# A convolution, attention and expert block on eight cores: waits, transfers and softmax buffers placed anew, dummy matmuls in front, three of v's nine taps on VectorE

## The chip, the cores and the metric

One Trainium2 chip, all 8 cores. Every core runs the same program on one image of 128 channels by 256 pixels; the weights go to all of them. Nothing is exchanged between the cores. The metric is the device time of the slowest core in microseconds (us).

## The reference, cut to what matters

```python
x = x + conv_attention(group_norm(x))        # per image, channels x pixels
t = tokens(x)
t = t + local_and_window_attention(layer_norm(t))
t = t + experts(layer_norm(t))

# conv_attention: channel layernorm, then for each of q, k, v a 1x1 conv and a depthwise 3x3 conv
q, k, v = (dwconv3x3(conv1x1(fm, w1), w_dw) ...)
q = softmax(q, axis=-1) * scale ; k = softmax(k, axis=-2)
out = q @ (k^T v) ; out = silu(out) ; out = conv1x1(out, w_out)

# attention: 16 window tokens attend to chunks of 15, each token to its window token and 17 neighbours
# experts: logits = x @ gate_W + gate_b; the softmax's two largest are kept for each token
for e in range(8):
    h = gelu(x @ W1[e] + b1[e])              # 128 -> 512
    out += weight[:, e] * (h @ W2[e] + b2[e])  # 512 -> 128
```

## The kernel before, in words

The program is one list of instructions for each engine, written by hand, with counting semaphores between them. An engine runs its list in order, so an instruction that waits holds all that stands behind it. There is no planner: the place of a line in its list is the order of the work.

**Loads.** SyncE's queue takes X (the image), `taps_w` (q's and k's 1x1 weights and taps), `attn_w`, then eight expert blocks of 514.5 KB (L375 to L379). ScalarE's queue takes `conv_w` (v's weights, its taps, the gains and biases), `con` (masks) and three small rows (L664 to L669).

**Head and convolutions, L404 to L451.** VectorE takes the statistics of X (L877, L879); two one-column matmuls average them by group (L406, L407), VectorE makes `gspread` (L882) and a third matmul (L411) gives the variance. The transposes of q's and k's 1x1 weights (L409, L412) stand on TensorE around it. ScalarE makes the group's 1/sqrt and with it `scaled_center` (L687 to L692); L416 centres the image, L419 gives the channel variance, L422 to L424 are the 1x1 convs. q's and v's depthwise convs are matmuls of a shifted image with a diagonal weight (`depthwise`, L427, nine taps, L432); GpSimd makes the diagonals (L817), ScalarE copies the image's side columns (L702, L703). k's nine taps are formed on VectorE (`key_tap`, L899).

**Conv attention, L441 to L477.** Softmax of q over heads (L925 to L937, exp on ScalarE L710), exp of k (L712), transposes, context matmul L460, `lin` L471, silu L721 between two table loads, output conv L476 and L477. `local_bias` (L463) adds the bias row of the neighbours' values, four 128-column tiles.

**Attention, L479 to L580.** Layernorm (rstd2, L674 and L676), projections, scores in 15 blocks of 16 queries by 32 keys, softmaxes on VectorE and ScalarE in two halves (`local_max`, `local_sum`, `local_divide`, L972 to L989), the window tokens (L532 to L540, exp L763, L1018), local outputs L552, and the projections into banks 5 and 6.

**Experts, L583 to L658.** float32 products are made from three passes of fp32r matmuls: high by high, low by high, high by low. So each of the 16 weight halves (`w_split`, 128x512) is rounded by ScalarE (`high_weights`, L678, L683) and its remainder is made by GpSimd (`low_weights`, L822, L826). The list of GpSimd has 14 of these, then the gate's arithmetic (L835 to L850), then the last two, then six additions of weighted expert outputs (L860). ScalarE makes 13 high halves before the gelus and the other three behind the last gelu of experts 2, 3 and 4 (L791). The activations are split too: a gelu into `hid` (L788), a rounding on VectorE (`high_tiles`, L1045) or as a second gelu on ScalarE (L790), the remainder on VectorE (`low_tiles`, L1054). `hidden(e)` (L584) and `output(e-1)` (L608) take turns on TensorE, 12 matmuls each.

The gate: logits matmul L635, top two and index on VectorE (L1069 to L1092), tanh on ScalarE (L796), then GpSimd (L835 to L845) and VectorE (L1096, L1100, L1102) in turns; the result is transposed (L651), copied, written to memory (L383) and read back for all partitions in four transfers (`share`, L386). `weigh(e)` (L1056) multiplies an expert's output with its share. On VectorE these stand behind fixed `low_tiles` calls (`WEIGHED_AFTER`), the first behind the first piece of expert 4.

## Time and profile before

| | |
|---|---|
| time, median of 3 runs | 86.31 us (85.95 to 86.69) |
| the profiled execution: time, span of its slowest core | 86.34 us, 84.6 us (core 3) |
| spans of the eight cores | 82.7, 84.0, 84.3, 84.6, 84.0, 83.1, 83.8, 82.5 us |
| busy, core 3 | PE 64.6, VectorE 49.0, ScalarE 46.5, GpSimd 37.4 us |
| chain that ended last | PE 63%, ScalarE 11%, VectorE 10%, DMA 8%, issue 3% |
| input transfers | 5.4 MB, all landed some 22 us into the span |

The span runs from a core's first to its last instruction. The profile's page divides it into 40 slices with the busy share of each engine and the TensorE clock that was granted. "Chain" is the chain of waits: followed back from the last instruction to what released each step. DVE is VectorE, ACT ScalarE, POOL GpSimd; PEld is the weight load of a matmul. A float32 matmul shows as x2, since it runs in two passes.

### The profile page before, as it was taken

To read this page: it belongs to the slowest core of one execution; us is meant where nothing else is said; L and a number is where in the kernel's file an instruction comes from. 1 tells how busy PE (TensorE), PEld (TensorE's weight loads), DVE (VectorE), ACT (ScalarE), POOL (GpSimd) and SP (SyncE) were. 2 spreads that over 40 slices of the span, in tenths; PEclk is the share of its full clock that TensorE was granted. 3 is DMA by queue.
4 is the path that set the end of the run, shared out by engine and by line. 5 is a ranking of instruction groups with operands and counts; after the bars stand their busy time and mean duration, and the time that the engine had idled before them with its cause. 6 is when DMAs were issued, how large, how long until landed. Compare 5 with 4: busy or idle time off the path is not lost.

```text
span 84.6 us, 1727 instructions; the slowest of 8 cores (82.5 to 84.6 us)
## 1 busy us (share of the span) xinstructions
PE 64.6 (76%) x623; PEld 56.7 (67%) x623; DVE 49.0 (58%) x122; ACT 46.5 (55%) x109; POOL 37.4 (44%) x54
## 2 busy tenths in 40 slices
PE   0043579999998979999689579900699999999740
PEld 0043257999985756897476379900699999999630
DVE  2951024896872056847670769300764579999960
ACT  4100527891483707755994968890006999669100
POOL 4913992699965000003595500008710148876200
PEclk9999999999999999999999999997556999888888
DMA  0969999997000000000000000000000763000001
GB/s 11 192 171 268 286 306 333 325 335 286 31 8 0 0 0 0 4 8 0 4 8 0 0 0 0 8 0 0 0 0 4 114 254 128 8 4 0 0 0 62
DMA packets 2780, 6.67 MB, mean 79 GB/s; under 512 B 450, under 2 KB 979, under 8 KB 2772
## 3 DMA queue, kind: packets, MB, share of 16 engines
q1 hardware_dynamic: 2336, 6.01, 22.7%
q10 hardware_dynamic: 436, 0.56, 2.8%
q8 instruction: 5, 0.08, 0.4%
q14 instruction: 3, 0.02, 0.1%
HBM read 6.43 MB, written 0.14 MB: 78 GB/s over the span
## 4 chain that ended last, share of the span: by engine, by line
PE 63%; ACT 11%; DVE 10%; DMA 8%; issue 3%; POOL 2%; SPq 0%; DVEq 0%; ACTq 0%
PE bank L608 15%; PE bank L584 11%; PE bank L432 9%; DMA taps_w<-in_taps 8%; DVE hid_split_lo L1054 3%; DVE prod_y L1061 2%; DVE hs_split_lo L1034 2%; ACT L715 2%; POOL w_split_lo L826 1%; ACT hid L788 1%; PE bank L416 1%; PE bank L419 1%; PE bank L502 1%; PE bank L464 1%; ACT w_split_hi L683 1%
## 5 line engine op out<-in xcount | busy, mean ns | idle before, releaser
L826 POOL TENSOR_TENSOR w_split_lo<-expert,w_split_hi 128x512 fp32r<-128x512 f32 x16 | 20.6, 1303 | 34.5 <-ACT w_split_hi L683 34.4
L788 ACT ACTIVATE hid<-bank,expert 128x256 f32<-128x256 f32 x32 | 13.8, 477 | 9.8 <-PE bank L584 9.6
L608 PE MATMUL bank<-hid_split_hi,w_split_hi 128*128 128x256 f32 x32 | 10.2, 319 | 5.3 <-DVE hid_split_lo L1054 5.3
L1054 DVE TENSOR_TENSOR hid_split_lo<-hid,hid_split_hi 128x512 fp32r<-128x512 f32 (+1 forms) x19 | 12.4, 671 | 0.8 <-ACT hid_split_hi L790 0.6
L608 PEld LDWEIGHTS bank<-hid_split_hi,w_split_hi 128*128 128x128 f32 x32 | 6.9, 217 | 5.7 <-issue 5.6
L584 PE MATMUL bank<-hs_split_hi,w_split_hi 128*128 128x256 f32 x32 | 9.8, 308 | 0.8 <-DVE hs_split_hi L1031 0.8
L608 PE MATMUL bank<-hid_split_lo,w_split_hi 128*128 128x256 f32 x32 | 10.0, 314 | 0.0
L608 PE MATMUL bank<-hid_split_hi,w_split_lo 128*128 128x256 f32 x32 | 9.8, 307 | 0.0
L584 PE MATMUL bank<-hs_split_lo,w_split_hi 128*128 128x256 f32 x32 | 9.3, 301 | 0.7 <-DVE hs_split_lo L1034 0.7
L683 ACT ACTIVATE w_split_hi<-expert 128x512 fp32r<-128x512 f32 x16 | 9.5, 626 | 0.0
L584 PE MATMUL bank<-hs_split_hi,w_split_lo 128*128 128x256 f32 x32 | 9.5, 299 | 0.0
L584 PEld LDWEIGHTS bank<-hs_split_hi,w_split_hi 128*128 128x128 f32 x32 | 6.8, 214 | 1.1 <-issue 1.1
L608 PEld LDWEIGHTS bank<-hid_split_lo,w_split_hi 128*128 128x128 f32 x32 | 7.0, 219 | 0.2
L584 PEld LDWEIGHTS bank<-hs_split_lo,w_split_hi 128*128 128x128 f32 x32 | 6.6, 210 | 0.9 <-DVE hs_split_lo L1034 0.9
L608 PEld LDWEIGHTS bank<-hid_split_hi,w_split_lo 128*128 128x128 f32 x32 | 7.0, 219 | 0.0
L584 PEld LDWEIGHTS bank<-hs_split_hi,w_split_lo 128*128 128x128 f32 x32 | 6.8, 213 | 0.0
L790 ACT ACTIVATE hid_split_hi<-bank,expert 128x256 fp32r<-128x256 f32 x14 | 6.8, 483 | 0.0
L1045 DVE CAST hid_split_hi<-hid 128x512 fp32r<-128x512 f32 (+1 forms) x11 | 5.2, 475 | 2.5 <-ACT hid L788 2.5
L860 POOL TENSOR_TENSOR X<-X,prod_y 128x256 f32<-128x256 f32 x6 | 5.5, 917 | 1.6 <-DVE prod_y L1061 1.0
L432 PEld LDWEIGHTS bank<-diag,q_side 128*128 128x128 f32 x36 | 5.5, 240 | 0.2
L432 PE MATMUL bank<-diag,q_side 128*128 128x128 f32 x36 | 5.3, 320 | 0.0
L406 PE MATMUL bank<-mv,off_group 128*128 128x1 f32 x2 | 0.6, 348 | 5.0 <-DVE mv L879 5.0
(233 smaller groups left out, 137.7 us busy)
## 6 DMA issues: line engine op xcount, KB each, us to landing
expert<-in_expert SPq DMA_DIRECT2D x8, 514.5 KB, 12.2
share<-comb_rows SPq DMA_DIRECT2D x4, 256.0 KB, 5.0
con<-in_const ACTq DMA_DIRECT2D x1, 342.0 KB, 6.8
attn_w<-in_attn SPq DMA_DIRECT2D x1, 324.0 KB, 7.9
conv_w<-in_conv ACTq DMA_DIRECT2D x1, 199.0 KB, 3.4
taps_w<-in_taps SPq DMA_DIRECT2D x1, 137.0 KB, 6.4
X<-in_x SPq DMA_DIRECT2D x1, 128.0 KB, 3.2
out<-X SPq DMA_DIRECT2D x1, 128.0 KB, 1.7
```

The lines of the kernel that those rows point to most:

```text
L432: t = mm(tile(out, half), neighbours(sides[x], x, y, half), tile(diag[m], 3 * n + y), start=(n == 0 and half == 0 and y == 0), stop=(n == ...
L584: return mm(P[f], tile(w_split[e][0][a], f), hs_split[b][:, :], start=(a, b) == PASSES[0], stop=(a, b) == PASSES[-1])
L608: t = mm(P[FT + e % Y_BANKS], tile(w_split[e][1][a], f), hid_split[e % 2][b][:, f * PIX:(f + 1) * PIX], start=(f == 0 and (a, b) == PASSES ...
L683: S(w_split[e][layer][0][:, :], raw_weight(e, layer), ACT.Copy).then_inc(w_hi, 1)
L715: nc.scalar.preload_act_table_set("silu_and_others")
L788: S(hid[e % 2][:, pixel], P[f], ACT.Gelu, bias=b1(e, f)).then_inc(gelu_done, 1)
L790: S(hid_split[e % 2][0][:, pixel], P[f], ACT.Gelu, bias=b1(e, f)).then_inc(gelu_hi, 1)
L826: G.tensor_tensor(w_split[e][layer][1][:, :], raw_weight(e, layer), w_split[e][layer][0][:, :].bitcast(F32), ALU.subtract).then_inc(w_read ...
L860: G.tensor_tensor(X2[:, :], X2[:, :], prod_y[e % Y_BANKS][:, :], ALU.add).then_inc(added, 1)
L1034: V.tensor_tensor(hs_split[1][:, :], hs[:, :], hs_split[0][:, :].bitcast(F32), ALU.subtract).then_inc(hs_lo, 1)
L1045: V.tensor_copy(hid_split[e % 2][0][:, part], hid[e % 2][:, part]).then_inc(hid_hi, 1)
L1054: V.tensor_tensor(low, hid[e % 2][:, part], high.bitcast(F32), ALU.subtract).then_inc(hid_lo, 1)
```

## The change

- **Transfers**: `taps_w` goes to the front of ScalarE's queue, `conv_w` to the second place of SyncE's; `attn_w` and `con` stand behind expert 1.
- **Dummies**: 16 matmuls of 256 columns on zeros (`keep_clock`) ahead of the first real one, then 2, 4 and 3 in the waits that follow. L411 now stands ahead of the first transpose.
- **GpSimd's head**: it makes `off_group` and `center` in place of VectorE, and zeroes the pads only after `xs`; two instead of three diagonals for v.
- **v's taps**: six taps stay on TensorE; the right column's three are formed on VectorE (`value_tap`) and added with one matmul per tile against the identity.
- **Softmaxes in PSUM**: q's exp and the two local exps are written where the scores stand, the window exp too, and VectorE divides from there. `hs` is made in PSUM (`hs_scaled`), so that the remainder's subtraction reads PSUM; the copy to `hs` comes last. The copy of `folded` goes from VectorE to ScalarE.
- **Order**: bias tiles spread, `center * X1` (L491) and the window mask (L535) moved, the window's value product (L532) ahead of the neighbours' (L526), the transpose of `pw` ahead of the shift of the first half.
- **Weight halves**: ScalarE makes all 16 high halves ahead of the gelus. GpSimd makes the low halves 0 to 10, waits for `aqs_ready`, makes the other five, and only then has the gate; none is left behind the gate.

```diff
@@ sync
-            sp.dma_start(taps_w[:, :], taps_d).then_inc(taps_in, 16)
-            sp.dma_start(attn_w[:, :], attn_d).then_inc(attn_in, 16)
+            sp.dma_start(conv_w[:, :], conv_d).then_inc(conv_in, 16)
             for e in range(NE):
+                if e == 2:
+                    sp.dma_start(attn_w[:, :], attn_d).then_inc(attn_in, 16)
+                    sp.dma_start(con[:, :], const_d).then_inc(const_in, 16)
@@ tensor
+            def keep_clock(i, count):
+                for _ in range(count):
+                    mm(P[i], idle[:, 0:C], idle[:, :], start=True, stop=True)
+            pe.wait_ge(idle_set, 1)
+            keep_clock(7, 16)
...
             mm(bank[1][:, 0:1], group, mv[:, 0:1], start=True, stop=True).then_inc(gmean_ready, 1)
+            keep_clock(7, 2)
+            pe.wait_ge(gspread_done, 1)
+            mm(bank[2][:, 0:1], group, gspread[:, :], start=True, stop=True).then_inc(gvar_ready, 1)
+            keep_clock(7, 4)
             pe.wait_ge(taps_in, 16)
             transpose(bank[3][:, 0:C], taps_w[:, 0:C], ident)
-            pe.wait_ge(gspread_done, 1)
-            mm(bank[2][:, 0:1], group, gspread[:, :], start=True, stop=True).then_inc(gvar_ready, 1)
...
             mm(P[4], scaled_center[:, :], xs[:, :], start=True, stop=True).then_inc(centered, 1)
+            keep_clock(7, 3)
...
-            for n in range(3):
+            for n in range(2):
                 pe.wait_ge(diag_made, 3 + n + 1)
                 pe.wait_ge(v_side_ready, n + 1)
-                if n == 2:
-                    pe.wait_ge(ek_ready, 1)
-                    turn(bank[4], ek, TILES).then_inc(ekT_ready, 1)
-                t = depthwise(1, P[2], v_side, n)
+                depthwise(1, P[2], v_side, n)
+            pe.wait_ge(ek_ready, 1)
+            turn(bank[4], ek, TILES).then_inc(ekT_ready, 1)
+            pe.wait_ge(vt_part, 3)
+            for k in range(TILES):
+                t = mm(tile(P[2], k), tile(v_part, k), ident, start=False, stop=True, skip_group_check=True)
...
-            for g in range(NG):
-                local_bias(g)
+            local_bias(0)
             pe.wait_ge(silu_ready, 1)
             mm(P[3], conv_out_c, silu[:, :], start=False, stop=True).then_inc(centered, 1)
             mm(P[7], conv_out_wt, silu[:, :], start=True, stop=True).then_inc(conv_done, 1)
+            local_bias(1)
+            local_bias(2)
...
@@ scalar
+            high_weights(0, 1)
             side_copies(q_side, q_side_ready)
-            high_weights(0, 1)
+            high_weights(1, 2)
             side_copies(v_side, v_side_ready)
-            high_weights(1, 7)
+            high_weights(2, 9)
+            act.wait_ge(fold_made, 1)
+            S(folded[:, :], P[3], ACT.Copy).then_inc(fold_copied, 1)
             act.wait_ge(qd_ready, 1)
-            S(qT[:, :], qT[:, :], ACT.Exp).then_inc(eq_ready, 1)
+            S(P[0], P[0], ACT.Exp).then_inc(eq_ready, 1)
...
+            high_weights(9, 10)
             act.wait_ge(ekT_ready, 1)
             S(ekT[:, :], P[4], ACT.Copy).then_inc(ekT_copied, 1)
-            nc.scalar.preload_act_table_set("silu_and_others")
             act.wait_ge(vT_ready, 1)
             S(vT[:, :], P[2], ACT.Copy).then_inc(vT_copied, 1)
-            high_weights(7, 8)
+            nc.scalar.preload_act_table_set("silu_and_others")
+            high_weights(10, 11)
...
             nc.scalar.preload_act_table_set("natural_log_exp_and_others")
+            high_weights(11, 13)
... # high_weights(13, 14), (14, 15), (15, 16) in place of (8, 9) to (12, 13)
-                    if e in (2, 3, 4) and f == FT - 1:
-                        high_weights(2 * NE - 5 + e, 2 * NE - 4 + e)
@@ gpsimd
-            low_weights(2, 2 * NE - 2)
+            low_weights(2, 11)
+            pool.wait_ge(aqs_ready, 1)
+            low_weights(11, 2 * NE)
... # the gate's arithmetic
-            low_weights(2 * NE - 2, 2 * NE)
@@ vector
+            def value_tap(y):
+                w = v_taps[:, 3 * y + 2:3 * y + 3]
+                src = v_side[2][:, 2 + y * HW:2 + y * HW + PIX]
+                if y == 0:
+                    dve.wait_ge(v_side_ready, 3)
+                    V.tensor_scalar(P[7], src, w, None, ALU.mult).then_inc(vt_part, 1)
+                else:
+                    dve.wait_ge(vt_part, y)
+                    V.scalar_tensor_tensor(v_part[:, :] if y == 2 else P[7], src, w, P[7], ALU.mult, ALU.add).then_inc(vt_part, 1)
+            value_tap(0)
+            value_tap(1)
             dve.wait_ge(eq_ready, 1)
-            V.tensor_reduce(qsum[:, :], heads(qT[:, :]), AX.X, ALU.add).then_inc(q_norm, 1)
+            V.tensor_reduce(qsum[:, :], heads(P[0]), AX.X, ALU.add).then_inc(q_norm, 1)
             dve.wait_ge(q_norm, 1)
             V.reciprocal(qrec[:, :], qsum[:, :]).then_inc(q_norm, 1)
+            value_tap(2)
...
-            V.tensor_tensor(hs[:, :], P[6], rstd3[:, :], ALU.mult).then_inc(hs_ready, 1)
-            dve.wait_ge(hs_ready, 1)
-            V.tensor_tensor(hs_split[1][:, :], hs[:, :], hs_split[0][:, :].bitcast(F32), ALU.subtract).then_inc(hs_lo, 1)
+            V.tensor_tensor(P[6], P[6], rstd3[:, :], ALU.mult).then_inc(hs_scaled, 1)
+            dve.wait_ge(hs_hi, 1)
+            dve.wait_ge(hs_scaled, 1)
+            V.tensor_tensor(hs_split[1][:, :], P[6], hs_split[0][:, :].bitcast(F32), ALU.subtract).then_inc(hs_lo, 1)
+            V.tensor_copy(hs[:, :], P[6]).then_inc(hs_ready, 1)
```

## Rows read from the trace of the kernel before

**Rows 1.** The chain of waits in order of time: start us, us, what.
```profile
1.23 6.44 DMA taps_w<-in_taps
9.58 1.21 PE bank L416 x2
13.38 0.85 PE bank L423 x2
15.09 5.13 PE bank L432 x36
20.66 2.68 PE bank L432 x24
28.14 1.08 PE bank L464 x8
29.23 0.64 PE bank L476 x2
66.86 1.41 PE bank L584 x12
79.52 1.88 PE bank L608 x12
```

**Rows 2.** Timeline, head: start us, us, engine, line, operation [idle before <-releaser].
```profile
5.68 0.22 DVE L882 SCALAR_TENSOR_TENSOR gspread<-bank,mv 128x1 f32<-128x1 f32 x1 [0.83 <-PE bank L406]
7.97 0.42 PE L411 MATMUL bank<-gspread,group 128*128 128x1 f32 x2
13.58 0.43 DVE L894 TENSOR_TENSOR q_side<-bank,rstd 128x256 f32<-128x256 f32 x1 [1.86 <-ACT rstd L676]
```

**Rows 3.** Timeline of the conv attention, same columns.
```profile
17.75 1.65 ACT L683 ACTIVATE w_split_hi<-expert 128x512 fp32r<-128x512 f32 x3
19.18 0.42 DVE L923 TENSOR_TENSOR k<-bank,k_acc 128x256 f32<-128x256 f32 x1
21.37 0.42 ACT L710 ACTIVATE qT<-qT 128x256 f32<-128x256 f32 x1 [1.96 <-DVE qT L929]
22.56 0.94 DVE L937 TENSOR_TENSOR qn<-qT,qrec 128x256 f32<-128x256 f32 x1
25.73 0.71 PE L460 MATMUL bank<-vT,ekT 128*128 128x128 f32 x4 [0.18 <-ACT vT L717]
31.57 0.47 ACT L674 ACTIVATE rstd<-bank,eps 128x256 f32<-128x256 f32 x1 [2.13 <-PE bank L480]
```

**Rows 4.** Timeline of the attention and the step into the experts, same columns.
```profile
39.63 1.43 DVE L989 TENSOR_TENSOR sl<-sl,lrec 128x224 f32<-128x224 f32 x1
47.77 1.33 DVE L1034 TENSOR_TENSOR hs_split_lo<-hs,hs_split_hi 128x256 fp32r<-128x256 f32 x1
```

**Rows 5.** Timeline of the experts, same columns.
```profile
52.77 0.18 DVE L1091 TENSOR_TENSOR gate_eq<-gate_order,con 128x32 f32<-128x32 uint32 x1
57.17 1.26 POOL L826 TENSOR_TENSOR w_split_lo<-expert,w_split_hi 128x512 fp32r<-128x512 f32 x1 [8.34 <-ACT w_split_hi L683]
59.98 0.55 PE L608 MATMUL bank<-hid_split_hi,w_split_hi 128*128 128x256 f32 x1 [4.78 <-DVE hid_split_lo L1054]
61.40 0.33 POOL L849 TENSOR_TENSOR gate_comb<-gate_hot,gate_share 128x16 f32<-128x16 f32 x1 [0.28 <-DVE gate_share L1102]
64.20 1.76 SPq L386 DMA_DIRECT2D share<-comb_rows  x4
69.53 0.48 DVE L1061 SCALAR_TENSOR_TENSOR prod_y<-bank,expert,share 128x256 f32<-128x256 f32 x1
```

**Rows 6.** Stretches of core 3, busy (x) of PE to POOL; then PEclk, DMA, GB/s.
```profile
62.00:63.00 1.00, 1.00 (x7) 0.96 (x5) 0.51 (x2) 0.00 (x0) 0.00 (x0) 0.50 0.00 0
76.00:77.00 1.00, 1.00 (x10) 1.00 (x9) 1.00 (x3) 0.67 (x2) 0.18 (x1) 0.81 0.03 8
```

**Rows 7.** A stretch of core 0, same columns.
```profile
41.00:43.00 2.00, 2.00 (x6) 1.57 (x6) 0.53 (x3) 1.16 (x5) 1.71 (x2) 0.59 0.00 0
```

**Rows 8.** Transfers of `share` (L386) on core 3.
```profile
DMA to landing us min/median/max: 4.2/5.0/5.7
```

More of the change, by code:

```diff
@@ L488, in _ @@
                 mm(bank[7][:, k * C:(k + 1) * C], ones[0:1, :], bv[:, :], start=(k == 0), stop=False, skip_group_check=True)
[L490 to L491 removed]
+            local_bias(3)
             pe.wait_ge(ak_ready, 1)
@@ L869, in _ @@
             V.memset(mean, 1.0 / C).then_inc(filled, 1)
-            dve.wait_ge(ident_made, 1)
-            V.tensor_scalar(center, ident, 1.0 / C, None, ALU.subtract).then_inc(center_made, 1)
-            dve.wait_ge(group_made, 1)
-            V.tensor_tensor(off_group, ident, group, ALU.subtract).then_inc(off_made, 1)
+            V.memset(idle[:, :].bitcast(F32), 0.0).then_inc(idle_set, 1)
             dve.wait_ge(x_in, 16)
@@ L979, in local_sum @@
                 dve.wait_ge(pl_exp, half + 1)
-                V.tensor_reduce(lsum[:, first:last], local_weights(half), AX.X, ALU.add).then_inc(pl_sum, 1)
+                V.tensor_reduce(lsum[:, first:last], local_scores(half), AX.X, ALU.add).then_inc(pl_sum, 1)
             def local_reciprocal(half):
```

78 lines of the change are left out of this document (40 added, 38 removed).

## The prediction, made before the changed kernel ran

> **What bounds the kernel now.** I read the chain of waits first. TensorE holds most of it, but its pieces are of four kinds. The first is a transfer: `taps_w` takes 6.44 us to land, until 7.67 us, and the first transpose waits for it [rows 1]. The second is TensorE at half its rate: the 128x256 matmul L423 takes 0.85 us and L416 takes 1.21, where the same shape takes 0.64 at L476, with its start-up; the 36 tap matmuls of q take 143 ns each, the 24 of v 112 [rows 1]. The page prints a granted clock of 1.00 there, yet these durations are those of the lower of the two levels, 1.2 against 2.4 GHz; the engine had hardly worked before. The third is the alternation of short steps between engines, from the softmaxes to the third layernorm. The fourth is in the experts: I read the timeline around the one long gap. From 55.2 to 59.98 us TensorE waits 4.78 us for a remainder on VectorE, and GpSimd starts weight remainder 13 only at 57.17, after 8.34 us of waiting for ScalarE's rounding [rows 5]. That rounding stands behind the gelus of expert 2. GpSimd's gate arithmetic stands behind the remainder; VectorE's reciprocal waits for it; and VectorE's `low_tiles(1)` wait behind the reciprocal. So one weight half that is not needed until expert 6 stops TensorE. Afterwards TensorE runs at a granted 0.50 until 65 us [rows 6].
>
> After 69.5 us VectorE is the bound: from the first `weigh` at 69.53 to TensorE's end at 81.40 it is 11.9 us [rows 1, 5], with VectorE busy for the whole of 76 to 77 us [rows 6]. The clock granted there, 0.81, hence matters little.
>
> **Head: −3.8 to q's taps.** `gspread` ends at 5.90, L411 begins at 7.97 because it stands behind the transpose [rows 2]. Now it stands ahead. 16 dummies take at most twice the 117 ns of a 256-column fp32r pass [rows 1], 3.8 us, and begin at about 1.6, so they may reach past 5.0, where the group means start; that costs between 0 and 0.4, I take 0.2. The two dummies behind the means end with `gspread`, or 0.1 later: L411 at 6.3, −1.7. The four and three further dummies lie in the time that ScalarE needs for `scaled_center` and the square; past that they could cost 0.2. Is the clock up by then? No row shows dummies. The bounds are no gain, and every matmul at the full rate. I take the full rate from L416 on, since 16 dummies keep the engine busy where it was idle. L416 and L419 then give 0.57 each, and the three 1x1 convs 0.42 each [rows 1]: TensorE is done with them at 15.09 − 1.7 − 1.14 − 1.27 = 11.0. `q_side` starts at 13.58 − 2.84 = 10.74 and ends at 11.2 [rows 2]. So L432 starts at 11.2 instead of 15.09, and with 36 x 112 ns ends at 15.2 instead of 20.2. `conv_w` moves behind X and loses its lead; it is wanted at 7.9 and has less ahead of it than `taps_w` had, so nothing. `attn_w` and `con` go behind two experts: with 2.2 MB of 5.4 MB by then, they land at about half of the 22 us, ahead of 15 us; nothing. GpSimd zeroes pads from 6.6 to 8.7 and has the diagonals in time; `off_group` and `center` on it take the place of idle time.
>
> **Conv attention: −5.7 in all at the context matmul.** VectorE forms k behind the 1x1 convs: k ends at 19.60 [rows 3], 4.5 behind 15.09. Three image writes of 0.4 now stand ahead of it, more than TensorE's 11.0 allows, so 16.0. Three passes of 0.36 give `qd` at 17.1. ScalarE has become the later one: from rstd at 10.65 it has nine roundings of 0.55 [rows 3], four side copies of 0.33 and `folded`, 0.38: 17.3. Before, it stood idle 1.96 us ahead of the exp at 21.37 [rows 3]. So the exp comes 4.1 earlier. Behind it: sum, reciprocal, third v tap and divide; the divide reads PSUM, where other passes take 0.43 while GpSimd works [rows 2] against its 0.94 [rows 3]. The third tap ends at 18.9, 4 matmuls 0.45, copy of v 0.4, and the context matmul starts at about 20.0 in place of 25.73 [rows 3]: −5.7. This contains 12 tap matmuls less and the table load behind v's copy. The two other taps lie in VectorE's wait for the exp. The table load and the rounding (1.3 + 0.55) fit behind v's copy up to silu, with 0.1 to spare.
>
> **To silu and rstd2: −0.65.** L476 waited behind four bias tiles, 1.08 us; three go, silu limits the gain to 0.7. Two of them, 0.54, now stand ahead of the variance matmul, in the wait for the square, and may show by 0.05. ScalarE's two roundings (1.1) fit into its 2.13 us of waiting [rows 3].
>
> **Attention: 0.** Three moves. L491 leaves the place ahead of the window scores, which wait for `ak` anyway. The neighbours' product goes behind the window product; it then stands ahead of the window scores and costs at most 0.3. The second divide, 1.43 us beside GpSimd, should take 0.43 from PSUM [rows 4], but the local outputs wait for ScalarE's copy of the transposed weights, which has the same list ahead of it less one rounding: −0.1. Bounds −0.4 and +0.4.
>
> **Into the experts: −0.65.** The remainder of `hs` takes 1.33 beside GpSimd [rows 4], and 0.43 from PSUM; of the 0.9, TensorE's six matmuls hide 0.25. The later copy to `hs` hides beside the remaining passes.
>
> **Experts: −6.6.** All roundings come early, so GpSimd's list is empty by the time of the gate: the last remainder is made at the layernorm. Its arithmetic, with VectorE's two reciprocals, took from 58.43 to 61.73 [rows 5]; its input is there at 52.95 [rows 5], so it ends at 56.3, in times of before. TensorE goes on at 55.2, needs 1.1 for nine passes, and then transposes at 56.4. `share` was issued 2.3 behind the transposed gate, now at 58.7; the first lands 4.2 later [rows 8]: 62.9. TensorE meanwhile does output(1)'s rest, hidden(3), output(2): hidden(4) starts at 59.7 (1.41 per block of twelve [rows 1]), and the first `weigh` follows 2.7 behind that start, as 69.53 followed 66.86 [rows 1, 5]: 62.4. So the transfer becomes the later one by 0.5, and `weigh` comes at 62.9, 6.6 earlier. This holds 4.78 of the gap and 2.3 of the half rate behind it, less the 0.5. From there I leave the 11.9 us: two remainders beside VectorE's work go, but the six additions begin earlier and lie beside the same passes. 0 to −0.5.
>
> **The sum.** −5.7 − 0.65 − 0 − 0.65 − 6.6 = −13.6 against the span of 84.6, so 71.0. The profiled execution took 86.34, 1.74 more than its span: 72.7. It lies 0.03 from the median of the runs. Other cores had their taps earlier and gain less there, but their spans were up to 2.1 shorter; I take the cores to come out alike.
>
> **Rivals.**
> *The clock falls earlier* (0.15). The page shows 0.81 late [rows 6] and, on core 0, 0.59 from 41 to 43 us [rows 7], after a stretch of small matmuls. If 0.81 held from the conv attention on, some 15 us of matmuls on the path up to the experts and 8 from there to the first `weigh` take 23% more, 5.3, less the 0.5 in which the transfer was late: 77.5; a half-rate stretch of 3 us on every core adds 1.5: 74.2. For it: the engine gets no pause now. Against it: 0.81 comes some 20 us into the experts, none in the equally dense 15 to 40 us. The Trainium skill (TensorE: Matmul & The Clock Gate, "Seeing it yourself") says that once three cores of a die run dense matmuls the whole die is taken to 13/16 of the clock and held there. The trace agrees with the level, 0.81 [rows 6]; by that rule, applied from the conv attention on, the time would be the 77.5 above.
> *The dummies do not bring the clock up* (0.1). Then the head gives 1.7 alone: the 1x1 convs end 2.4 later and q's taps take 1.1 more; VectorE's k follows, +3 at the context: 75.7.
> *The gate becomes the bound* (0.1). The shares land by the longest time, 5.7 [rows 8], or GpSimd reaches the gate late because its last remainder waits for ScalarE's last rounding: 1.5 to 2.5 of the 6.6 stay, 74.7.
> *Slower than before* (0.01): ScalarE's first rounding now stands ahead of q's side copies and waits for expert 0's transfer. It decides once that lands 14 us or more behind 11.2, at 25; the first 1.1 MB being there by 8 us speaks against it. At 27 us it gives 88.3.
> *No change* (0.01): the wait in front of L608 is another one than I read, and the head is given back at it.
>
> **Numbers.** The forecast has 0.63: 72.7, its own range 71.3 to 74. Low end 70.7: attention −0.4, VectorE's last stretch −0.5, no dummy delay −0.2, the share early by 0.5 and 0.4 for a core that gains all. High end 76.5 takes in the dummies, the gate and half of the clock. 1% is about what a measurement of this kernel tells from no change; faster 0.98, within it 0.01, slower 0.01.
>
> **What would show it.** L411 near 6.3 and L423 at 0.43 with L432 from 11.2; the context matmul near 20.0; the remainder of `hs` at 0.43; no gap in front of `output(1)` and a clock of 1.00 behind it; the first `weigh` some 56 us into the span, released by the transfer. It is wrong if the clock row shows 0.81 or 0.50 ahead of the experts on most cores, or if TensorE waits for GpSimd's remainders instead.

## The result, and the profile after

The changed kernel takes 77.69 us (76.75 to 78.9, 4 executions) beside 86.13 (85.77 to 86.69) for the kernel before. The ratio is 0.887, with a 95% interval of 0.8765 to 0.8977. Run again in the first set of experiments, it took 76.25 us (76.06 to 78.46) at a ratio of 0.883 (0.8777 to 0.8882). The medians hold every execution, the ratios only those in which no die ran disturbed. By the first ratio the time is 76.4 us; by the median, 77.69. The ratio makes the gain 9.7 us where I forecast 13.6. The high end of the range was 76.5: the first figure lies just inside it, the second beyond it. The profiled execution took 76.8 us with a span of 75.1.

I read the cores first (span and mean granted TensorE clock), since one slow core sets the time:

```profile
core 1: 70.8 us, clock 0.987
core 3: 75.1 us, clock 0.955
core 6: 71.3 us, clock 1.000
```

Core 1 is where I forecast the slowest core to be, 71.0. Core 3 is 4.1 later than that. To find what those two do differently, this table gives starts of the same instructions in us; the forecast column is the start before less the sum of the prediction up to there.

| Start of | forecast | core 3 | core 1 |
|---|---|---|---|
| matmul with `gspread` (L411, now L422) | 6.3 | 5.63 | 6.43 |
| q's taps (L432, now L447) | 11.2 | 10.72 | 11.43 |
| k on VectorE | 16.0 | 14.86 | 15.56 |
| q's exp on ScalarE | 17.3 | 18.07 | 18.39 |
| context matmul | 20.0 | 20.75 | 21.07 |
| copy to `xc` behind the output conv | 23.5 | 26.19 | 24.58 |
| first pass of expert 0 | 41.2 | 46.08 | 41.96 |
| first `weigh` | 55.9 | 60.86 | 56.42 |
| end of the span | 71.0 | 75.1 | 70.8 |

The 4.9 us by which core 3 comes late to its first expert fall into three pieces: 0.75 up to the context matmul, 1.9 from there to the copy to `xc`, and 2.2 from that copy on. Behind the first pass nothing more is lost: core 3 is 5.0 late at the first `weigh` and 4.1 at the end. The chain of waits of core 3 (start us, us, what) names the first two:

```profile
5.47 11.77 DMA expert<-in_expert
17.27 0.63 ACT w_split_hi L702
18.17 0.28 ACT bank L732
21.59 0.35 DVE context L978
21.94 4.33 DVE parbias L979
26.27 0.34 DVE xc L982
```

L732 is q's exp, and it stands behind a weight rounding that waits for a transfer. L979 is a pass of two columns that lasts 4.3 us. The timeline of core 3 (start us, us, engine, line, operation) shows both beside GpSimd's work:

```profile
15.16 11.09 POOL L850 TENSOR_TENSOR w_split_lo<-expert,w_split_hi 128x512 fp32r<-128x512 f32 x9
16.00 1.90 ACT L702 ACTIVATE w_split_hi<-expert 128x512 fp32r<-128x512 f32 x3 [0.53 <-DMA expert<-in_expert]
18.07 0.38 ACT L732 ACTIVATE bank<-bank 128x256 f32<-128x256 f32 x1
21.85 4.42 DVE L979 TENSOR_SCALAR parbias<-con,conv_w 128x2 f32<-128x2 f32 x1
26.19 0.41 DVE L982 COPY xc<-bank 128x256 f32<-128x256 f32 x1
60.86 0.48 DVE L1096 SCALAR_TENSOR_TENSOR prod_y<-bank,expert,share 128x256 f32<-128x256 f32 x1 [0.27 <-DMA share<-comb_rows]
```

GpSimd forms nine remainders without a pause, from 15.16 to 26.25. `parbias` starts at 21.85 and ends at 26.27, within 0.02 us of the end of that run. The copy to `xc` stands behind it on VectorE, though TensorE had started the output conv at 23.53. The same places on core 1:

```profile
15.81 11.10 POOL L850 TENSOR_TENSOR w_split_lo<-expert,w_split_hi 128x512 fp32r<-128x512 f32 x9
22.17 1.07 DVE L979 TENSOR_SCALAR parbias<-con,conv_w 128x2 f32<-128x2 f32 x1
24.58 0.42 DVE L982 COPY xc<-bank 128x256 f32<-128x256 f32 x1 [1.34 <-PE bank L493]
42.26 0.43 DVE L1068 TENSOR_TENSOR hs_split_lo<-bank,hs_split_hi 128x256 fp32r<-128x256 f32 x1
46.62 0.67 POOL L862 TENSOR_TENSOR gate_hot<-gate_eq 128x16 f32<-128x16 f32 x1 [3.39 <-DVE gate_eq L1126]
```

GpSimd has the same run of nine here, but `parbias` ends at 23.24, where six of the nine are done (15.81 + 6 x 1.233 = 23.21); VectorE then waits 1.34 us for TensorE, as it should. Over the eight cores `parbias` took 4.06, 1.07, 4.22, 4.42, 3.90, 0.23, 0.55 and 4.80 us. It ends 0.02 to 0.04 us behind the end of one of the remainders every time: behind the sixth on cores 1, 5 and 6, behind the ninth on the other five. So it gets in between two remainders or not at all while they run.

The third piece is the clock. Stretches of core 3: the busy time of PE, PEld, DVE, ACT and POOL with counts, then the granted clock, the DMA share and GB/s.

```profile
24.00:28.00 4.00, 2.18 (x12) 1.56 (x11) 3.42 (x4) 1.78 (x4) 2.25 (x2) 1.00 0.00 0
28.00:32.00 4.00, 4.00 (x14) 2.62 (x12) 2.02 (x7) 2.37 (x5) 1.03 (x1) 0.56 0.01 2
32.00:36.00 4.00, 4.00 (x131) 3.59 (x131) 1.43 (x5) 1.54 (x6) 1.47 (x2) 0.59 0.02 6
```

While `parbias` holds the copy back TensorE is busy for 2.18 us of four. Behind that it has a granted 0.56 and 0.59 on average, so mostly the lower level of 1.2 GHz, up to 36 us. On core 1 the same stretches have 1.00.

The pause does not always bring this. Core 7 had the longest `parbias` of all, 4.80 us, and kept its clock:

```profile
24.00:28.00 4.00, 1.80 (x10) 1.20 (x9) 3.76 (x4) 1.58 (x3) 2.59 (x3) 1.00 0.00 0
28.00:32.00 4.00, 3.78 (x117) 2.82 (x117) 2.54 (x9) 2.83 (x6) 0.76 (x1) 1.00 0.00 2
```

Cores 0, 4 and 7 had the long pass and the full rate. From the copy to `xc` to the first pass they need 17.3 us, as the cores with the short pass do (17.4). The forecast had 17.7. Core 2 needs 18.7 and core 3 19.9. From the clock of each 1 us I estimate some 3.4 us of half rate on core 2 and 6.8 on core 3, so these cost 1.4 and 2.6 us against cores 0, 4 and 7.

### The profile page after: what moved, and what is told of

Same layout as the page of the kernel before. It is cut to its first block, busy times and chain, and to the rows that moved or that the text cites. A ratio compares the mean times of both kernels' runs of the same rounds, so it can differ in the third digit from the quotient of the medians.

```text
span 75.1 us, 1767 instructions; the slowest of 8 cores (70.8 to 75.1 us)
## 1 busy us (share of the span) xinstructions
PE 63.5 (85%) x640; PEld 55.8 (74%) x640; DVE 47.9 (64%) x124; ACT 47.0 (63%) x110; POOL 37.5 (50%) x55
## 3 DMA queue, kind: packets, MB, share of 16 engines
HBM read 6.43 MB, written 0.14 MB: 87 GB/s over the span
## 4 chain that ended last, share of the span: by engine, by line
PE 43%; DVE 18%; DMA 16%; ACT 6%; SPq 6%; POOL 4%; issue 3%; DVEq 0%
DMA expert<-in_expert 16%; PE bank L628 10%; PE bank L604 10%; DVE parbias L979 6%; DVE hid_split_lo L1089 4%; SPq L384 4%; PE bank L520 2%; DVE prod_y L1096 2%; PE bank L528 2%; PE bank L512 2%; PE bank L507 2%; PE bank L554 1%; ACT w_split_hi L702 1%; DVE hid_split_hi L1080 1%; PE bank L405 1%
## 5 line engine op out<-in xcount | busy, mean ns | idle before, releaser
L850 POOL TENSOR_TENSOR w_split_lo<-expert,w_split_hi 128x512 fp32r<-128x512 f32 x16 | 19.9, 1272 | 14.8 <-ACT w_split_hi L702 10.1
L810 ACT ACTIVATE hid<-bank,expert 128x256 f32<-128x256 f32 x32 | 13.6, 479 | 3.7 <-PE bank L604 3.7
L628 PE MATMUL bank<-hid_split_hi,w_split_hi 128*128 128x256 f32 x32 | 9.2, 288 | 0.9 <-DVE hid_split_lo L1089 0.9
L628 PE MATMUL bank<-hid_split_lo,w_split_hi 128*128 128x256 f32 x32 | 9.2, 286 | 0.0
L628 PE MATMUL bank<-hid_split_hi,w_split_lo 128*128 128x256 f32 x32 | 8.9, 279 | 0.0
L604 PEld LDWEIGHTS bank<-hs_split_hi,w_split_hi 128*128 128x128 f32 x32 | 6.0, 188 | 1.1 <-issue 1.1
L628 PEld LDWEIGHTS bank<-hid_split_hi,w_split_hi 128*128 128x128 f32 x32 | 6.0, 188 | 1.1 <-issue 1.0
L412 PE MATMUL bank<-idle 128*128 128x256 f32 x25 | 5.3, 369 | 1.7 <-DVE idle L894 1.7
L628 PEld LDWEIGHTS bank<-hid_split_lo,w_split_hi 128*128 128x128 f32 x32 | 6.0, 188 | 0.2
L628 PEld LDWEIGHTS bank<-hid_split_hi,w_split_lo 128*128 128x128 f32 x32 | 6.0, 188 | 0.0
L412 PEld LDWEIGHTS bank<-idle 128*128 128x128 f32 x25 | 4.6, 264 | 1.7 <-DVE idle L894 1.7
L447 PEld LDWEIGHTS bank<-diag,q_side 128*128 128x128 f32 x36 | 4.1, 192 | 0.6 <-POOL diag L841 0.6
```

The costliest lines, as they stand in the source:

```text
L412: mm(P[i], idle[:, 0:C], idle[:, :], start=True, stop=True)
L447: t = mm(tile(out, half), neighbours(sides[x], x, y, half), tile(diag[m], 3 * n + y), start=(n == 0 and half == 0 and y == 0), stop=(m == ...
L604: return mm(P[f], tile(w_split[e][0][a], f), hs_split[b][:, :], start=(a, b) == PASSES[0], stop=(a, b) == PASSES[-1])
L628: t = mm(P[FT + e % Y_BANKS], tile(w_split[e][1][a], f), hid_split[e % 2][b][:, f * PIX:(f + 1) * PIX], start=(f == 0 and (a, b) == PASSES ...
L810: S(hid[e % 2][:, pixel], P[f], ACT.Gelu, bias=b1(e, f)).then_inc(gelu_done, 1)
L850: G.tensor_tensor(w_split[e][layer][1][:, :], raw_weight(e, layer), w_split[e][layer][0][:, :].bitcast(F32), ALU.subtract).then_inc(w_read ...
```

## The experiments

The times are medians with the lowest and highest, the ratios stand against the kernel before on the same chip (medians 86.2 to 86.4). The kernels ran in three sets; where two kernels of different sets are compared, the difference by the ratios agrees with that by the medians within 0.4 us.

### The changed kernel again

> The changed kernel again, as the yardstick of this set. Expected: near 77 us and about 0.89 of the kernel before. Theory 1 (the expert stage gives what was forecast, the stage from the context matmul to the third layernorm loses): on every core the first weigh stands 14 to 15 us behind the first expert pass; the copy of the centred image (xc2) comes 0.7 us behind the start of the output conv where VectorE's parbias (128x2) is short, and 2 to 2.7 us behind it where parbias lasts 4 us. Theory 2 (the clock): at least one core shows a granted 0.5 for some 4 us between 24 and 40 us, and the slowest core is such a core.

76.25 us, ratio 0.883, as above. `parbias` took 3.0 to 3.7 us on four cores and 0.6 to 1.2 on the other four; in a run of nine it ends behind the sixth or the ninth remainder, as above. Cores 3, 4, 5 and 7 have spans of 74.1 to 74.4, cores 1, 2 and 6 of 70.8 to 71.2. Which cores are late changes; that some are does not. Nor do the late ones have one reason. The long pass is on cores 0, 4, 5 and 7, and core 0, which kept the full rate and had `share` in time, ends at 73.0. Core 7 has the half rate behind the pass. Core 3 has a pass of 1.22 us, but its exp starts at 20.40 and its clock stands at 0.50 from 22 to 24 us. Cores 4 and 5 keep the full rate, and their first `weigh` comes 16.0 and 15.8 us behind the first pass in place of 14.4, against the expectation. They wait for the transfer of `share`, which lands 5.5 and 5.2 us after its issue. On core 4:

```profile
60.01 0.48 DVE L1096 SCALAR_TENSOR_TENSOR prod_y<-bank,expert,share 128x256 f32<-128x256 f32 x1 [1.54 <-DMA share<-comb_rows]
```

### `parbias` on GpSimd

```diff
             G.tensor_copy(wn[:, 0:NW], const("pick")).then_inc(pick_ready, 1)
+            G.tensor_scalar(parbias[:, :], const("parscale"), col("bq"), None, ALU.mult).then_inc(parbias_ready, 1)
 ...
-            V.tensor_scalar(parbias[:, :], const("parscale"), col("bq"), None, ALU.mult).then_inc(parbias_ready, 1)
```

> The changed kernel with parbias made by GpSimd ahead of its long run of remainders, in place of VectorE behind the context product. Theory 1, VectorE's instruction waits for a pause in GpSimd's run: no core has the wait, xc2 comes 0.7 us behind the output conv on all eight, 1.5 to 1.9 us less on the slowest core: about 75.3 us. If the pause that it left on TensorE also brought the half rate, fewer cores show a granted 0.5 and it is another 1 us less. Rival, the wait is hidden or the late stages are bound elsewhere: within 0.4 us of the changed kernel of this set.

74.64 us (74.2 to 76.22), ratio 0.861 (0.856 to 0.866): 1.6 us less than the changed kernel in the same set. The copy to `xc` follows the start of the output conv by 0.73 or 0.74 us on all eight cores, where the changed kernel had 0.74 to 3.0. Two cores stay late, 3 and 5, with spans of 73.5 and 73.3 against 71.0 to 72.1 elsewhere. Timeline of core 3:

```profile
15.98 1.15 ACT L702 ACTIVATE w_split_hi<-expert 128x512 fp32r<-128x512 f32 x2 [2.14 <-DMA expert<-in_expert]
17.47 1.15 ACT L702 ACTIVATE w_split_hi<-expert 128x512 fp32r<-128x512 f32 x2 [0.33 <-DMA expert<-in_expert]
19.13 0.63 ACT L702 ACTIVATE w_split_hi<-expert 128x512 fp32r<-128x512 f32 x1 [0.51 <-DMA expert<-in_expert]
19.93 0.38 ACT L732 ACTIVATE bank<-bank 128x256 f32<-128x256 f32 x1
```

and its stretches:

```profile
18.00:20.00 2.00, 0.49 (x5) 0.30 (x3) 0.00 (x0) 1.49 (x5) 2.00 (x3) 1.00 0.91 292
20.00:24.00 4.00, 3.03 (x15) 2.52 (x16) 1.86 (x7) 3.53 (x9) 4.00 (x4) 0.81 0.30 121
```

k starts at 15.25 on this core, and the exp comes 4.7 us behind it. ScalarE waits three times for the experts' transfers, 2.98 us in all, for roundings that no one needs then. TensorE is busy 0.49 us of two meanwhile, and afterwards its granted clock averages 0.81 over 4 us. Core 7 was as idle (0.51 us of the same two) and kept 1.00. So the wait for `parbias` is one cause, worth 1.6 us, and the roundings ahead of the exp look like a second; the run with later roundings below tests that.

### `parbias` back where it stood

```diff
+            dve.wait_ge(const_in, 16)
+            V.tensor_scalar(parbias[:, :], const("parscale"), col("bq"), None, ALU.mult).then_inc(parbias_ready, 1)
             dve.wait_ge(qc_ready, 1)
             V.tensor_copy(qc[:, :], P[5]).then_inc(qc_copied, 1)
 ...
-            V.tensor_scalar(parbias[:, :], const("parscale"), col("bq"), None, ALU.mult).then_inc(parbias_ready, 1)
```

> The changed kernel with parbias back on VectorE where it stood before, ahead of the copy of qc. Theory 1, it is GpSimd's run and not the place: parbias starts near 19.9 us and lasts up to 6 us on some cores, until GpSimd's run ends near 26; qc and the context product come later by as much, 2 to 4 us more than the changed kernel (79 to 81 us). Rival, the new place is what costs: parbias takes 1.2 us as before and the time falls by 1.5 to 1.9 us.

83.77 us (81.56 to 85.14, six executions, without an interval), more than the 79 to 81 expected. In the profiled execution, the shortest of the six, `parbias` took 0.39 to 1.34 us on seven cores and 5.72 on core 7. Timeline of core 7:

```profile
15.58 11.07 POOL L850 TENSOR_TENSOR w_split_lo<-expert,w_split_hi 128x512 fp32r<-128x512 f32 x9
20.96 5.72 DVE L974 TENSOR_SCALAR parbias<-con,conv_w 128x2 f32<-128x2 f32 x1
26.59 0.41 DVE L976 COPY qc<-bank 128x256 f32<-128x256 f32 x1
27.41 1.19 PE L489 MATMUL bank<-qc,context 128*128 128x256 f32 x2 [4.38 <-DVE context L980]
```

and its stretches:

```profile
24.00:28.00 4.00, 0.59 (x2) 0.53 (x3) 3.26 (x3) 0.00 (x0) 2.65 (x3) 0.74 0.00 0
28.00:32.00 4.00, 4.00 (x10) 2.31 (x8) 0.60 (x2) 2.82 (x4) 0.00 (x0) 0.50 0.00 0
```

Again the pass ends with GpSimd's run: 20.96 + 5.72 = 26.68 against 15.58 + 11.07 = 26.65. On the other seven it got in behind the fourth or fifth remainder. So the old place is no cure; the long unbroken run beside it is what it loses to. In the kernel before, the run was of five, 6.37 us, and the pass took 1.16 to 1.17 us on every core, ending behind the fourth or the fifth; it lay in a wait of VectorE. Here it holds up `qc` as well, and the one bad core makes the whole slower than with the pass behind the context. In each of the other five executions two to four cores had spans of 78 to 83 us; what they waited for no trace shows.

### The last three weight halves as before

```diff
-            high_weights(13, 14)
 ...
-            high_weights(14, 15)
 ...
-            high_weights(15, 16)
 ...
+                    if e in (2, 3, 4) and f == FT - 1:
+                        high_weights(2 * NE - 5 + e, 2 * NE - 4 + e)
 ...
-            low_weights(11, 2 * NE)
+            low_weights(11, 2 * NE - 2)
 ...
+            low_weights(2 * NE - 2, 2 * NE)
```

> The changed kernel with the last three weight halves as before: ScalarE rounds 13 to 15 behind the last gelu of experts 2, 3 and 4, GpSimd makes 14 and 15 behind the gate. Theory 1, the gap in the experts came from the order of these halves: TensorE waits 4.5 to 5 us ahead of output(1) again and runs at half the rate behind it; 6 to 7 us more than the changed kernel (83 to 84 us). Rival, the gate or the shares bind anyway: 1 to 3 us more.

84.32 us (83.37 to 87.17), ratio 0.971 (0.963 to 0.980): 8.1 us more than the changed kernel. The gap is back, to the hundredth. Timeline of core 3:

```profile
51.68 1.26 POOL L849 TENSOR_TENSOR w_split_lo<-expert,w_split_hi 128x512 fp32r<-128x512 f32 x1 [19.12 <-ACT w_split_hi L702]
54.49 0.35 PE L628 MATMUL bank<-hid_split_hi,w_split_hi 128*128 128x256 f32 x1 [4.78 <-DVE hid_split_lo L1089]
```

4.78 us is the length of the wait before [rows 5]. The gate's transpose comes 13.4 to 13.7 us behind the first pass instead of 8.5. The first `weigh` comes 20.5 to 21.0 behind it instead of 14.4 to 14.8.

### The order of the weight halves alone

```diff
 (kernel before, with only this order of the change)
+            high_weights(8, 10)
 ...
-                    if e in (2, 3, 4) and f == FT - 1:
-                        high_weights(2 * NE - 5 + e, 2 * NE - 4 + e)
 ...
-            low_weights(2, 2 * NE - 2)
+            low_weights(2, 2 * NE)
 ...
-            low_weights(2 * NE - 2, 2 * NE)
```

The later `high_weights` calls move up by two halves each, so that the last one stands in the third layernorm.

> The kernel before with the order of the weight halves alone: all 16 rounded ahead of the gelus (two behind the table load after silu, one in each later place of before, two at the end), all remainders ahead of the gate. Theory 1, this order holds the whole of the forecast for the experts: the gap of 4.8 us and the half rate behind it go, 6.6 us less on every core, 79.6 us. Rival, without the shorter steps ahead of it the shares come too late or ScalarE's extra two roundings hold the variance: 2 us less of gain, 81.6 us.

79.44 us (78.97 to 80.12), ratio 0.921 (0.917 to 0.925): 6.8 us less than before. Alone the order gives about the 6.6 of my sum, and that is 70% of the 9.7 us that the whole change gives; taking it out of the changed kernel costs 8.1. On four cores the first `weigh` waits 0.4 to 1.1 us for `share` here.

### Without dummies

```diff
-            pe.wait_ge(idle_set, 1)
-            keep_clock(7, 16)
 ...
-            keep_clock(7, 2)
 ...
-            keep_clock(7, 4)
 ...
-            keep_clock(7, 3)
```

> The changed kernel without its 25 dummy matmuls. Theory 1, the dummies bring the full rate to the 1x1 convs and q's taps, but the exp of q waits for ScalarE, which waits for the transfers of experts 3 and 4, so little of it is left: k comes 1.5 to 3 us later, at 17.5 to 18.5 us, the exp near 19 to 20.5, and the time is 0.5 to 1.5 us above the changed kernel (76.25 in the last set). Rival, the head sets the end: 3 us above it. Second rival, no effect.

76.13 us (75.23 to 77.76), ratio 0.878 (0.872 to 0.883), the same as with them, and not the 0.5 to 1.5 us more that I expected. k comes later, 16.1 to 18.1 us against 14.9 to 16.8, but q's exp does not: 18.3 to 20.2 against 18.0 to 19.2. ScalarE stood behind its transfers anyway, and the head's gain was lost in that wait.

### The roundings behind the exp

```diff
-            high_weights(2, 9)
+            high_weights(2, 6)
 ...
-            high_weights(9, 10)
+            high_weights(6, 7)
 ...
-            high_weights(10, 11)
+            high_weights(7, 8)
 ...
-            high_weights(11, 13)
+            high_weights(8, 10)
 ...
             local_exp(1)
+            high_weights(10, 13)
             act.wait_ge(vw_proj, 1)
```

> The changed kernel with four roundings ahead of q's exp in place of seven (halves 2 to 5); the other places take the halves three later, and 10 to 12 go into ScalarE's wait for the neighbours' values. Theory 1, the exp of q waits for the transfer of expert 4 through ScalarE's list: the exp follows its input, 1.4 us behind the start of k's last addition, so at 16.3 us on cores with k at 14.9 and at 18.2 on those with k at 16.8, the context matmul 1 to 3 us earlier on the late cores, and the time 1 to 2 us below the changed kernel. Rival, VectorE's instruction in GpSimd's run (parbias) takes the gain back, as GpSimd's run lasts as long: less than 0.5 us.

73.06 us (72.11 to 73.33), ratio 0.843 (0.838 to 0.849): 3.2 us less than the changed kernel where 1 to 2 were expected, with `parbias` left on VectorE behind the context. Timeline of core 3:

```profile
15.23 7.43 POOL L851 TENSOR_TENSOR w_split_lo<-expert,w_split_hi 128x512 fp32r<-128x512 f32 x6
15.42 1.15 ACT L702 ACTIVATE w_split_hi<-expert 128x512 fp32r<-128x512 f32 x2 [1.88 <-DMA expert<-in_expert]
16.74 0.38 ACT L732 ACTIVATE bank<-bank 128x256 f32<-128x256 f32 x1
20.55 0.91 DVE L980 TENSOR_SCALAR parbias<-con,conv_w 128x2 f32<-128x2 f32 x1
22.96 0.42 DVE L983 COPY xc<-bank 128x256 f32<-128x256 f32 x1 [1.50 <-PE bank L493]
```

The exp follows k by 1.4 to 2.0 us on every core. GpSimd's runs are of five and six remainders now; `parbias` gets in behind the fifth here and takes 0.91 us, on core 0 0.70. On the other six cores it starts when the run has ended and takes 0.22. The stretch from 16 to 60 us has a granted clock of 1.00 on all eight cores; this is core 5's:

```profile
16.00:60.00 44.00, 41.63 (x513) 36.70 (x513) 28.68 (x87) 34.38 (x81) 21.98 (x24) 1.00 0.21 66
```

One edit removes all three pieces of the lateness. The weight halves still end before the gelus.

### Both: roundings later and `parbias` on GpSimd

The two edits together.

> Both together: parbias on GpSimd and the roundings later. Theory 1: 1 to 2 us below the kernel with parbias on GpSimd alone (74.6 in the last set), so about 73.2 us, with no parbias wait, and fewer cores at a granted 0.5 near 22 to 27 us, since TensorE no longer waits about 1 us for the exp there. Rival, the granted clock falls on one core or another wherever TensorE pauses: the slowest core stays where it was, within 0.4 us of 74.6.

73.08 us (72.75 to 74.02), ratio 0.846 (0.842 to 0.849). The move of `parbias` adds nothing once the run is broken up. The 1.6 us that it gave above were the price of the run. What now makes some cores late stands elsewhere: in this profiled execution cores 2 to 5 wait 1.1 to 1.3 us for `share` at the first `weigh`, and cores 4 and 5, with k at 16.8 and 16.5 besides, have the longest spans, 72.1 and 71.9.

### Both, without dummies

The edit of "Without dummies", made on the kernel with both edits.

> The kernel with later roundings and parbias on GpSimd (73.1 us in the last set), without the dummies. Theory 1, the dummies were worth nothing in the changed kernel (76.1 without, 76.25 with) only because q's exp waited for transfers anyway; now the exp follows k, and k without dummies came at 16.1 to 18.1 us on the eight cores, against 14.9 to 16.8 with: 1 to 1.5 us more, 74.2 us. Rival, the dummies are worth nothing anywhere, since where the rate does not rise in time they delay the group means themselves: within 0.4 us of 73.1.

74.25 us (73.96 to 74.69), ratio 0.861 (0.854 to 0.869) against 0.846: the dummies are worth about 1.2 us here, where nothing hides them. k stands at 16.7 to 17.7 us on the eight cores, with them at 15.1 to 16.8. Timeline of core 3, where two matmuls of 256 columns take 1.19 and 1.06 us:

```profile
8.11 1.19 PE L426 MATMUL bank<-xs,scaled_center 128*128 128x256 f32 x2 [0.65 <-ACT scaled_center L706]
10.85 1.06 PE L432 MATMUL bank<-xc,first_w 128*128 128x256 f32 x2
```

### Both, with 14 and 1 dummies in place of 16 and 4

```diff
-            keep_clock(7, 16)
+            keep_clock(7, 14)
 ...
-            keep_clock(7, 4)
+            keep_clock(7, 1)
```

> The same kernel with 14, 2, 1 and 3 dummies in place of 16, 2, 4 and 3. On the cores that are still at half the rate at 6.8 us the four dummies ahead of the transposes last 0.85 us (0.21 each), and the centring matmul starts at 8.23 instead of 7.2 to 7.6. Theory 1, they hold it: it starts at 7.4 to 7.7 on these cores, the slowest core gains 0.5 to 0.8, 72.4 us. Rival, with less work on TensorE the rate rises later on more cores, k comes later: 73.5 to 74.5 us.

73.58 us (73.24 to 73.95), ratio 0.854 (0.846 to 0.861); the interval overlaps that of the full number, so it is no gain, and a loss of 0.5 us by the medians that is not certain. The cores differ more: k at 14.6 to 14.9 us on four of them, 16.4 to 17.5 on the others, spans 68.8 to 71.8.

### Both, with all taps of v on TensorE

```diff
-            for n in range(2):
+            for n in range(3):
                 pe.wait_ge(diag_made, 3 + n + 1)
                 pe.wait_ge(v_side_ready, n + 1)
-                depthwise(1, P[2], v_side, n)
+                t = depthwise(1, P[2], v_side, n)
+            t.then_inc(vT_ready, 1)
 ...
-            pe.wait_ge(vt_part, 3)
-            for k in range(TILES):
-                t = mm(tile(P[2], k), tile(v_part, k), ident, start=False, stop=True, skip_group_check=True)
-            t.then_inc(vT_ready, 1)
```

with the three passes of `value_tap` taken off VectorE and the third diagonal formed on GpSimd.

> The same kernel with all nine of v's taps on TensorE and none on VectorE; v's transposed sum is copied when it is ready, the transposes of exp(k) stand behind it. Theory 1, the 12 matmuls (1.3 us) lie in TensorE's wait for the exps, and VectorE's three passes lay in its own: the chain from q's exp to the context loses the third tap (0.39) and the four adding matmuls (0.45) and gains ScalarE's early copy of v: same or up to 0.5 us less, 72.8 us. Rival, the forecast's reading that the taps on VectorE are part of the gain: 0.8 to 1.3 us more, 74.1 us.

74.3 us (73.88 to 74.75), ratio 0.860 (0.853 to 0.868): 1.2 us more. The timeline of core 3:

```profile
17.22 4.18 PE L447 MATMUL bank<-diag,v_side 128*128 128x128 f32 x36
21.66 0.38 ACT L734 ACTIVATE ekT<-bank 128x256 f32<-128x256 f32 x1 [2.00 <-PE bank L405]
```

36 tap matmuls take 4.18 us where the 24 take 2.84, and ScalarE waits 2.00 us for the transposes behind them. From k to the context matmul it is 5.55 us on every core, with the taps on VectorE 4.5. So this part of the change is a gain, of about 1 us.

### Both, with the softmax and `hs` from SBUF again

```diff
-                V.tensor_tensor(local_weights(half), local_scores(half), per_query(lrec, half), ALU.mult).then_inc(pl_ready, 1)
+                V.tensor_tensor(local_weights(half), local_weights(half), per_query(lrec, half), ALU.mult).then_inc(pl_ready, 1)
 ...
-            V.tensor_tensor(P[6], P[6], rstd3[:, :], ALU.mult).then_inc(hs_scaled, 1)
+            V.tensor_tensor(hs[:, :], P[6], rstd3[:, :], ALU.mult).then_inc(hs_ready, 1)
 ...
-            V.tensor_tensor(hs_split[1][:, :], P[6], hs_split[0][:, :].bitcast(F32), ALU.subtract).then_inc(hs_lo, 1)
+            V.tensor_tensor(hs_split[1][:, :], hs[:, :], hs_split[0][:, :].bitcast(F32), ALU.subtract).then_inc(hs_lo, 1)
```

> The same kernel with the local softmax weights and hs in SBUF again (exp, sum and divide in place there; the remainder of hs from SBUF). Theory 1, VectorE's passes with two SBUF operands are held by GpSimd: the remainder of hs takes 1.3 in place of 0.43 us beside the last weight remainder, the first gelu's input comes 0.65 later, the second divide takes 1.4 only where GpSimd is at work: 0.6 to 1.0 us more, 73.9 us. Rival, ScalarE's table load ahead of the gelus hides it: no change.

The exp and the sum of the local softmax go back to SBUF with the divide. 73.79 us (73.34 to 74.25), ratio 0.855 (0.847 to 0.863): 0.7 us more by the medians, though the intervals overlap a little. Timeline of core 3:

```profile
40.85 1.33 DVE L1068 TENSOR_TENSOR hs_split_lo<-hs,hs_split_hi 128x256 fp32r<-128x256 f32 x1
```

That is the length of before [rows 4], and 0.43 us from PSUM. From the first pass to the gate's transpose it is 9.3 us with this edit and 8.5 without. The second divide of the local softmax takes 0.39 us either way, and took 1.43 before [rows 4]. From SBUF it starts at 33.00 here, just where GpSimd's first remainder of a run ends (31.82 + 1.27 = 33.09), so this run did not show what it costs in the middle of one.

## Why the prediction was right in sign and too fast

**The experts (−6.6): right in the profiled execution, too good for some cores of others.** First pass to first `weigh` was to be 14.7 us and is 14.78 on core 3 and 14.46 on core 1. Done alone the reordering gives 6.8 us. The gate waits for VectorE's `gate_eq`, not for GpSimd's last remainder. The transfer of `share` releases the first `weigh` on core 3 alone here, after 0.27 us of waiting. In the same kernel run again it came 1.5 and 1.3 us too late on two cores, and so it did by 0.4 to 1.7 us on some cores of most later kernels. So the half of "the gate becomes the bound" that speaks of shares landing late did come out there, near the low end of its 1.5 to 2.5 us.

**Into the experts and attention (−0.65 and 0): right in size.** `hs`'s remainder takes 0.43 us. The copy to `xc` and the first pass lie 17.4 us apart on core 1; they lay 17.7 apart on core 3 before. With `hs` from SBUF the kernel takes 0.7 us more.

**VectorE's last stretch (0 to −0.5): mis-sized.** From the first `weigh` to the last addition it is 11.6 us on core 3 and 11.8 on core 1, 12.5 before on both: −0.7 to −0.9.

**The step that was not there: `parbias`.** My sum priced the tiles that go and the passes that move, but not this one: two columns, moved behind the context on VectorE, with the copy to `xc` queued behind it. It had cost 1.17 us before, inside a wait. I had given GpSimd all roundings "early" and counted that as its gain at the gate, and did not ask what runs beside nine remainders in a row. It costs 1.9 us on core 3 directly. The half rate that followed on cores 3 and 2 cost a further 2.6 and 1.4; cores 0, 4 and 7 had the same pass without it. Moving it alone gives 1.6 us of the whole time, since the second cause then keeps two cores late.

**The step that was mis-sized: q's exp at 17.3.** I counted nine roundings of 0.55 us as work and left their transfers out. The transfer of this half was on its way until 17.25. Measured is 18.0 to 19.2 us, and up to 20.4 when the same kernel ran again. A rounding in front of work that does not need it, as I had read it in front of the gate [rows 5], now stood in front of the exp, in a milder form. k itself came earlier than my 16.0, at 14.86 on core 3 and 15.56 on core 1; that gain was lost in the same wait, and it is why the context matmul is only 0.75 late on core 3. Putting those roundings behind the exp gives 3.2 us. The move of `parbias` alone gives 1.6 of them, and the other 1.6 come with the earlier exp.

**The head (−3.8): right on some cores, in part by luck.** L422 starts at 5.63 to 6.54, near 6.3, but by two errors that offset each other. I took the group means to start at 5.0 as before, held up by 0.2 through the dummies. The statistics end at 3.94 to 4.55 instead of 4.85, as VectorE no longer makes `off_group` and `center` ahead of them; I had counted nothing for that. And the group means start only at 4.95 to 5.25, when the 16 dummies are done. Without dummies they start 0.15 us behind the statistics, so the dummies hold them up by 0.6 to 1.2 us. But the full rate is not reached at once everywhere. TensorE of core 3:

```profile
1.67 3.44 PE L412 MATMUL bank<-idle 128*128 128x256 f32 x16 [1.67 <-DVE idle L894]
7.19 0.67 PE L430 MATMUL bank<-xs,scaled_center 128*128 128x256 f32 x2 [0.38 <-ACT scaled_center L711]
8.43 0.67 PE L434 MATMUL bank<-sq,mean 128*128 128x256 f32 x2 [0.22 <-ACT sq L716]
```

and of core 6:

```profile
1.67 3.78 PE L412 MATMUL bank<-idle 128*128 128x256 f32 x16 [1.67 <-DVE idle L894]
3.76 0.18 DVE L900 BATCH_NORM_AGGREGATE mv<-stats 128x2 f32<-128x6 f32 x1
5.25 0.42 PE L418 MATMUL bank<-mv,off_group 128*128 128x1 f32 x2
8.23 1.09 PE L430 MATMUL bank<-xs,scaled_center 128*128 128x256 f32 x2
10.78 0.60 PE L437 MATMUL bank<-xc,first_w 128*128 128x256 f32 x2
```

Both start the 16 dummies at 1.67. On core 3 the pair L430 takes 0.67 us, on core 6 it takes 1.09 and only L437 at 10.78 is fast. Cores 2, 5 and 6 have k at 16.7 to 16.8, the others at 14.9 to 15.6. On the slow cores the four further dummies also run at half rate and stand ahead of L430. I took one value for all cores and let them come out alike; the spans run from 70.8 to 75.1, and the slowest core sets the time. Yet in this kernel it cost nothing, because the exp waited for the transfers: without any dummy the time is the same. With the wait gone they are worth 1.2 us net of what they hold up.

**The rivals.** "The dummies do not bring the clock up" holds for three cores in the head and priced nothing, for the reason just given. "The clock falls earlier" came out in part, and by another mechanism than the one I feared. On cores 2 and 3 TensorE fell to half rate from 28 us on, behind a pause; it did not fall to 0.81 ahead of the experts on any core. The price, 1.5 us for 3 us at half rate, was right: core 2 lost 1.4 in some 3.4 us. But on core 3 the stretch was twice as long, and it stood on two cores, not on every one. The Trainium skill (TensorE: Matmul & The Clock Gate, "Seeing it yourself") has a whole die at 13/16 once three of its cores run dense matmuls. Here the late stretch from 60 to 68 us averages 0.88 on cores 0 and 1 alone, and with the roundings moved all eight cores have 1.00 from 16 to 68 us at a higher load, so the measurement speaks against the rule for this kernel. Nor does the whole die go together in the kernel before: from 72 to 74 us cores 6 and 7 have 0.81, cores 4 and 5 of the same die 1.00.

**What stays open.** That the pause has a part in lowering the clock is argued, not isolated: in the changed kernel and its variants each stretch at half rate that begins between 20 and 30 us follows one, and with the pauses gone they are gone. But a pause is not enough, as cores 0, 4 and 7 show, and what makes the difference between them and cores 2 and 3 was not found. Why the first transfer of `share` lands 3.1 us after its issue on some cores and up to 5.6 on others was not looked into, and it bears on the slowest cores of the best kernels. Why the full rate comes on some cores 3 us earlier than on others was not found either. Nor was why `parbias` gets in behind the sixth of nine remainders on some cores and only behind the ninth on others. Of the 32 records in four runs with this place and this run of nine, ten end behind the sixth, 21 behind the ninth and one behind a later single remainder; none behind the seventh or eighth.

The best kernels here are the two with the roundings behind the exp: 73.1 us, ratio 0.843 to 0.846, below both the kernel before and the changed one. That is 0.4 us from the 72.7 that I gave for the change, so the two waits were most of the miss. The nearness is not a proof of the sum: their cores end at 69.2 to 72.1 where I had 71.0 for all, the fast ones ahead of the forecast, the slow ones late by the head and by `share`.

## What to carry to other kernels

When work is moved "early" on an engine, look up what it waits for there, not only how long it takes: a rounding that waits for a transfer holds everything behind it. Keep small VectorE passes on SBUF out of the time in which GpSimd works without a pause, however few columns they have, or break the run; and price a moved pass even if it has two columns. With many cores, sum for the slowest of them: a step that goes well on five of eight is worth what it gives to the other three.

## What the runs showed of the hardware

A VectorE pass of 128x2 from SBUF to SBUF takes 0.22 us at best and up to 4.80 and 5.72 us beside a run of GpSimd passes of 1.23 us each. Wherever it met such a run it ended 0.02 to 0.04 us behind the end of one of these passes, most often of the last. VectorE passes that read PSUM take 0.42 us in the same run. The Trainium skill (SBUF — State Buffer, "Who interferes with whom") says that VectorE and GpSimd share a pair of SBUF ports under an exclusive lock. The traces agree that the two exclude each other, but the wait is not for one instruction of the other engine; it lasted over three of them in a row on core 3 (4.42 us against 1.23).

The other surprise is how different the cores are at the same program: with 16 dummies from 1.67 us on, the pair of 256-column matmuls at 7.2 to 8.2 us takes 0.67 us on some cores and 1.09 on others. Without dummies it takes 1.19 on core 3, and the eight cores lie within 1.04 us at k.
